# Weight products with the high half first, and x pairs issued ahead of a waiting row tile

## The diff under test

`times_w` issues the 16 products with the high half of `agg` first, behind a wait for the high half alone, and then the 8 products with the low half behind the wait for that. Row tile 11 is issued one unit later and row tile 13 two units later, so that all eight x pairs stand ahead of row tile 13. Features of pair u are split at unit u of chunk 8, where pairs 0 to 5 were a unit earlier, and no pair is split ahead of the first unit of the first graph.

```diff
-           (6, 4): [8], (6, 6): [9], (7, 0): [10], (7, 1): [11], (7, 4): [12], (7, 6): [13], (8, 2): [14], (8, 7): [15]}
-
-EARLY_PAIRS = 1
+           (6, 4): [8], (6, 6): [9], (7, 0): [10], (7, 2): [11], (7, 4): [12], (8, 0): [13], (8, 2): [14], (8, 7): [15]}
+
+EARLY_PAIRS = 0
-X_PAIR_AT = {(7, 1): [0], (7, 2): [1], (7, 3): [2], (7, 4): [3], (7, 5): [4], (7, 6): [5], (7, 7): [6], (8, 0): [7]}
-
-X_FEAT_AT = {(7, 7): [0], (8, 0): [1], (8, 1): [2], (8, 2): [3], (8, 3): [4], (8, 4): [5], (8, 6): [6], (8, 7): [7]}
+X_PAIR_AT = {(7, 1): [0], (7, 2): [1], (7, 3): [2], (7, 4): [3], (7, 5): [4], (7, 6): [5], (7, 7): [6, 7]}
+
+X_FEAT_AT = {(8, u): [u] for u in range(8)}
@@ times_w
-                    pe.wait_ge(agg_lo, b * CPB + j + 3)
+                    pe.wait_ge(agg_hi, b * NJ + j + 1)
                     if j == 0:
                         pe.wait_ge(deg_ready, 1)
                     pe.wait_ge(summed, b * NT + TPC * j + 1)
@@
                             for s in range(2):
                                 pe.matmul(y_ps[i][:, 0:D], agg[:, 0, k, cols], w0s[:, k, s, :],
                                           start=(k == 0 and s == 0), stop=False)
+                    pe.wait_ge(agg_lo, b * CPB + j + 3)
+                    for i in range(TPC):
+                        cols = slice(i * P, (i + 1) * P)
+                        for k in range(DK):
                             last = pe.matmul(y_ps[i][:, 0:D], agg[:, 1, k, cols], w0s[:, k, 0, :],
                                              start=False, stop=(k == DK - 1))
                         last.then_inc(y_ready, 1)
```

## What the kernel has to compute

```python
# layer 0
d = (sum(adj, -1) + 1e-5) ** -0.5
x1 = layernorm(x + (d[:, :, None] * adj * d[:, None, :]) @ (x @ W0) + bias)
# layer 1
agg = eps * x1 + adj @ x1
h = silu(rmsnorm(agg @ W1 + b1, rms_weight))      # 256 -> 1024
y = layernorm(x1 + h @ W2 + b2)                   # 1024 -> 256
```

## Where the time went without the edit

| what | value |
|---|---|
| median of three runs | 2453.89 us |
| profiled execution, its time | 2454.93 us |
| its span in the profile | 2453.1 us |
| TensorE matmuls busy | 2287.4 us (93%) |
| VectorE busy | 1893.4 us (77%) |
| ScalarE busy | 1611.2 us (66%) |
| GpSimd busy | 1097.6 us (45%) |
| mean granted TensorE clock | 0.988 of full speed |
| transposing one row tile, VectorE, L697 | about 2.3 us |
| low half of one feature tile, VectorE, L709, mean | 0.65 us |
| low half of one unit, VectorE, L722, mean | 1.29 us |

### Its profile

One profiled execution on the slowest core, in us unless ns is written; L12 is line 12 of the kernel. 1 busy time (PEld: TensorE's weight loads), 2 busy tenths in 40 slices (PEclk: granted clock), 3 DMA queues, 4 the chain that ended last, 5 costly groups with the idle time before them and its releaser, 6 DMA issues. The chain is left out here.

```text
span 2453.1 us, 32243 instructions
## 1 busy us (share of the span) xinstructions
PE 2287.4 (93%) x11024; PEld 1917.2 (78%) x11024; DVE 1893.4 (77%) x2899; ACT 1611.2 (66%) x2621; POOL 1097.6 (45%) x811
## 2 busy tenths in 40 slices
PE   0499999999999999999999999988999999999997
PEld 0388788788878878878878878866888888888886
DVE  3577777777767777687677777546999999999997
ACT  4557656646746755755846754436888888888884
POOL 0233333334333334244243243335767676676763
PEclk9999999999999999999999999998999999999998
DMA  9658957957956965975975971110222121212211
GB/s 198 125 123 192 209 131 186 225 128 173 222 133 153 230 145 138 235 163 133 229 170 138 216 175 44 69 54 35 65 65 76 55 78 53 78 53 78 60 54 52
DMA packets 170660, 315.18 MB, mean 128 GB/s; under 512 B 30464, under 2 KB 81152, under 8 KB 163328
## 3 DMA queue, kind: packets, MB, share of 16 engines
q1 hardware_dynamic: 165888, 296.34, 51.4%
q10 hardware_dynamic: 4608, 16.78, 1.8%
HBM read 262.68 MB, written 50.33 MB: 128 GB/s over the span
## 5 line engine op out<-in xcount | busy, mean ns | idle before, releaser
L922 PE MATMUL bank<-unit_hi,feat 128*128 128x512 f32 x2048 | 804.9, 393 | 30.4 <-DVE unit_lo L722 26.9
L540 ACT CAST unit_hi<-at 128x1024 fp32r<-128x1024 f32 x512 | 535.7, 1048 | 431.2 <-PE bank L924 430.1
L923 PE MATMUL bank<-unit_lo,feat 128*128 128x512 f32 x2048 | 800.8, 391 | 0.0
L924 PE MATMUL bank<-unit_hi,feat 128*128 128x512 f32 x2048 | 800.3, 391 | 0.0
L722 DVE TENSOR_TENSOR unit_lo<-at,unit_hi 128x1024 fp32r<-128x1024 f32 x368 | 472.7, 1290 | 287.6 <-ACT unit_hi L540 285.8
L643 POOL TENSOR_TENSOR unit_lo<-at,unit_hi 128x1024 fp32r<-128x1024 f32 x144 | 359.7, 2498 | 742.8 <-ACT unit_hi L540 742.8
L922 PEld LDWEIGHTS bank<-unit_hi,feat 128*128 128x128 f32 x2048 | 386.7, 189 | 118.3 <-DVE unit_lo L722 24.5
L924 PEld LDWEIGHTS bank<-unit_hi,feat 128*128 128x128 f32 x2048 | 386.6, 189 | 81.6
L923 PEld LDWEIGHTS bank<-unit_lo,feat 128*128 128x128 f32 x2048 | 386.9, 189 | 78.6
L1320 PE MATMUL bank<-w2s,s_hi 128*128 128x512 f32 x1024 | 364.5, 400 | 3.6 <-DVE out L1211 3.6
L1137 POOL TENSOR_TENSOR sum_sq<-sum_sq,sq 128x512 f32<-128x512 f32 x224 | 293.1, 1308 | 78.9 <-ACT sq L1103 38.6
(11 more groups left out here) (96 smaller groups left out, 3024.4 us busy)
## 6 DMA issues: line engine op xcount, KB each, us to landing
sum_rows<-adj SPq DMA_DIRECT2D x400, 256.0 KB, 5.0
third<-adj SPq DMA_DIRECT2D x148, 256.0 KB, 6.5
x_rows<-adj SPq DMA_DIRECT2D x148, 256.0 KB, 6.2
feat_x<-x SPq DMA_DIRECT2D x256, 64.0 KB, 5.0
third<-x SPq DMA_DIRECT2D x512, 32.0 KB, 3.8
x_scratch<-x SPq DMA_DIRECT2D x32, 512.0 KB, 6.2
agg_scratch<-agg_rows ACTq DMA_DIRECT2D x32, 512.0 KB, 6.5
agg_raw<-agg_scratch SPq DMA_DIRECT2D x32, 512.0 KB, 4.2
```

The lines of the kernel that those rows point to most:

```text
L540: act.copy(ring_view(unit_hi, b, c, u), at_unit(c, u)).then_inc(hi_ready, 1)
L922: pe.matmul(out, f_hi, hi[:, tt, :], start=(t == 0), stop=False)
L923: pe.matmul(out, f_hi, lo[:, tt, :], start=False, stop=False)
L924: last = pe.matmul(out, f_lo, hi[:, tt, :], start=False, stop=(t == NT - 1))
```

## Expected

The prediction took TensorE to bound the aggregation. Its terms, weight products 8, changes of graph 9 and opening 1, summed to 18 us (0.7%), giving 2436 us, range 2427 to 2447; faster 0.88, same 0.08, slower 0.04.

## Measured

The edit saved 1.4% of the run time.

The changed kernel takes 2419.40 us (median of four runs, 2419.32 to 2420.85) against 2452.85 us before (four runs, 2451.56 to 2456.81). The ratio is 0.9863, with a 95% interval of 0.985 to 0.9875: 33.5 us faster, nearly twice the 18 us of the prediction.

A forecast was written before the change was run, and what follows sets the result against it.

The forecast's parts named there:

- The weight products: Chunk 3 in each of eight graphs: starting on agg's high half gains 8 to 9 us of 9.5 us waiting.
- VectorE's slack in that stretch: At the weight products of chunk 3: VectorE's next low halves have about 1 us of slack.
- The changes of graph: Seven changes of graph: x pairs issued ahead of row tile 13 gain about 1.3 us each, 9 us, not the whole.
- The residual stall that was feared: At changes of graph, about units 3 to 5: VectorE's slack only 0 to 1 us, so not the whole wait goes.
- The opening: Ahead of the first unit: one pair less shortens the opening wait by about 1 us.
- The danger named for the other side: Changes of graph: VectorE's queue makes TensorE wait 5 us instead of 2, 21 us more, about 2466 us; slower 0.04.

## Looking back

### Why the prediction was right in its direction and too small

**The main cause** is the order of the loads. Before, row tile 13 was issued ahead of the last three x pairs of the next graph. Its issue had to wait until VectorE had transposed row tile 10 out of its place, at 287.55 us in the first change of graph, so SyncE stood from 284.74 to 287.58; the three pairs were issued from 289.36 on, behind its megabyte, ScalarE stood still for 5.14 us, and TensorE for 2.02 us. These two lines of the kernel before are SyncE's last pairs ahead of row tile 13 and VectorE's transpose of row tile 10:

```profile
281.02 3.72 SPq L420 DMA_DIRECT2D feat_x<-x  x8
285.25 2.30 DVE L697 STREAM_TRANSPOSE at<-sum_rows 128x2048 f32<-128x2048 f32 x1
```

With row tile 13 alone moved behind the pairs, and nothing else of the change but the eighth pair's issue a unit earlier, the kernel took 2429.93 us against 2452.63, and the waits of TensorE for VectorE's low halves fell from 16.0 us to 0.2 (120 to 1560 us, seven changes of graph). That is 22.7 of the 33.5 us. The sixth pair gained twice by it: it was issued 4.7 us sooner (284.6 instead of 289.36; of the difference 2.84 us were SyncE's wait and 1.74 us the issues of row tile 13), and its transfers landed 3.8 us behind their issue instead of 6.1, in the median. That these 2.3 us come from the megabyte ahead of them is argued, not shown.

The Trainium skill says, in "DMA: Bandwidth & Descriptors", section "Anatomy of one DMA — SWDGE (gpsimd) path", that DMA engines do not wait on semaphores: any such wait happens on the issuing sequencer before dispatch. The trace agrees for these loads, which SyncE issues: no pair was issued between 284.74 and 287.58 us.

**The weight products: right, and a little more.** The step said that the high half is complete before TensorE arrives and that sixteen products cover the rest, 8 to 9 of 9.5 us. In the changed kernel TensorE starts on the high half without a pause, and the low half is ready 0.6 us before it is wanted (second graph); the stretches lost 10.8 us, that is the waits of 9.5 us and about 0.17 us more at each: the matmul ahead of the wait takes 0.39 us, its follower starts 0.23 us behind it where one is ready, and this overlap of 0.16 us was lost. VectorE's slack in that stretch, guessed at 1 us, did hold: the new waits behind it are two, of 0.3 us each.

**The changes of graph: the mechanism was right, the term was mis-sized, and this step failed.** It said: about 1.3 us for each of seven, 9 us, "and not the whole". Measured in the two traces it was 24.0 us, 3.4 us each. Two mistakes are in it.

- The residual stall that was feared did not come. The step took VectorE's slack for 0 to 1 us, with the features' low halves just ahead of their unit, and so left about 1 us of each stall standing; all seven waits went, 15.8 us. The low halves did not get cheaper: their mean rose from 0.65 us to 0.74 in the changed kernel. With the loads moved alone, and the features where they were, the stalls went as well (2430.05 us), so the order of the loads was enough, and the later features brought no stall back. How much slack VectorE had is not shown.
- The stall was priced by its waiting time alone. Behind three of the seven stalls the granted clock was at 0.5 for some microseconds, which cost 6.2 us more, worked out from the granted clock of the stretches. The starts of the matmuls, 0.23 us apart in a full stream, say the same: the seven gaps hold 16.9 us more than that (15.8 of waiting, and 0.16 us at each for the overlap that was lost), and the matmuls behind them come 6.3 us too late, 6.1 of these behind the three. That is 23.2 of the 24.0 us.

The clock was in the trace before, in the row after the wait: a first matmul of 0.79 us and followers 0.43 us apart. The wait view alone doesn't show it.

The Trainium skill says, in "Advanced Engine Details and Errata", section "Clock Domains", that TensorE's array clock is gated to 1.2 GHz when idle. The trace agrees where the clock fell, with 0.50 behind a wait of 2.83 us, and also shows waits of 1.88 to 2.15 us behind which it stayed at full speed.

**The parts don't add up, for the same reason.** With the weight products changed alone the kernel gained 6.0 us, since the clock then fell behind all seven stalls instead of three; on top of the loads and features it gained 9.8 us. The stalls were equally long in both (16.1 and 15.8 us); the stalls and falls are those of one profiled execution of each kernel. With stalls shortened to 0.6 to 1.4 us by later features, and loads as before, the clock did not fall, and the weight products gained 9.35 us. So it was shown that shortening the stalls, and not only removing them, frees the other part's gain. Why the clock fell more often with the faster weight products is open: no run varied that alone.

**The opening: right.** About 1 us was said, for one pair less; the wait fell from 7.87 to 7.07 us, and the first weight products started 0.6 us sooner. The later feature splits, beside the moved loads, bring nothing else: with loads and features changed the kernel took 2429.18 us, with the loads alone 2430.05. The danger named for the other side, VectorE's queue making TensorE wait 5 us, did not come either.

### What to carry to other kernels

A queue that issues in program order is a queue of waits as well: look for the load whose own wait ends late and whose data is wanted late, and put it behind those that are wanted soon. Price a stall of TensorE by the distance between equal points of two periods, one with and one without it, and look at the matmuls behind it; the waiting time is a lower bound. Look at the shortest, the median and the longest of a group of short instructions before pricing them by their mean.

### What was not expected of the hardware

In an otherwise full stream of matmuls, pauses of 2.0 to 3.1 us were enough for the granted clock to fall to 0.5: 7 of 7 such pauses in one kernel, and in another 3 of 7 of 1.9 to 2.9 us, among them one of 2.05 us but not one of 2.15 us. So the length of the pause alone doesn't decide. Each fall cost 1.7 to 2.8 us by the granted clock, between half of its pause and all of it.

The runs of the kernel before lay between 2449.2 and 2456.9 us on one chip (13 runs), with mean granted clocks of 0.987 to 0.990; without the long stalls the spread was 1.5 us in the changed kernel and 1.6 us with the pairs ahead alone. That the number of falls differs from run to run would fit this, but it is not shown: the traces are of one execution of each kernel.

VectorE's feature instruction took 0.44 to 2.63 us for the same shape in one change of graph of the changed kernel; the long one, from 300.1 us on, ran beside a low half that GpSimd made from 299.97 to 302.45. Of the 128 in one execution 17 took over 1.5 us in the changed kernel, 7 in the kernel before, and 23 with the features later alone; every one of them began while GpSimd was making a low half. What makes them long is not shown beyond that.
